# A gated recurrent layer on eight cores: gates computed in a pass over x ahead, chunks sorted by expert, the expert pair added on VectorE

### What is the reference?

```python
def layer(x):                                   # x: (8, 4096, 1024)
    xn = layernorm(x)
    # recurrent part
    key, value, query = xn @ Wk.T + bk, xn @ Wv.T + bv, xn @ Wq.T + bq
    kp = tanh(key @ Wkp.T + bkp) * phase_scale
    qp = tanh(query @ Wqp.T + bqp) * phase_scale
    mem_r = cumsum(value * cos(kp)) ; mem_i = cumsum(value * sin(kp))   # within 64 rows
    ret = (mem_r * cos(qp) + mem_i * sin(qp)) / sqrt(1024)
    s = xn + layernorm(ret, ln_g, ln_b) @ Wo.T + bo
    # gate: 64 experts of 1024 x 1024, chosen for each chunk of 128 rows
    proj = mean_over_chunk(xn) @ hyperplanes                            # 6 numbers
    e1 = sum((proj > 0) * 2**i) ; e2 = e1 ^ (2 ** argmin(abs(proj)))
    g = silu(0.5 * (xn @ E[e1] + xn @ E[e2]))
    return x + s * g
```

### Which lines change?

Before the loop, all 32 chunks of x are loaded once for their statistics. TensorE forms each chunk's column sums of the normalized rows (a product of the rows' 1/std with x, four chunks in four groups of 32 columns), transposes them, and VectorE finds both experts of all 32 chunks at once. It sorts the chunks by (odd expert, even expert) and writes three lists of indices: for the x rows, for the expert rows, and for the output rows. Where a chunk has the same expert as its predecessor in the same place, the index lies outside the bounds, and the load moves nothing. The loop runs over the sorted chunks; x is loaded a second time, and the output stored, by indirect transfers from GpSimd. The expert buffers are now four (a pair for either half of the columns), VectorE adds a pair into one of two bf16 buffers, and TensorE makes 8 matmuls in place of 16. ScalarE normalizes the rows into bf16, which are transposed as bf16, and it adds the rounding constant for the phase, so that VectorE takes one pass in place of two. The gate product comes three steps after the phases instead of two; the load of a pair is issued when the pair two steps ahead of it has been added.

```diff
-        ew = [sb(f"ew{k}", [128, NJ * 512], BF16) for k in range(NSL)]      # NSL = 6
+        ew = [sb(f"ew{k}", [128, NJ * 512], BF16) for k in range(4)]
+        sm = [sb(f"sm{k}", [128, NJ * 512], BF16) for k in range(2)]
...
+        # xp: 16 places for the first pass: xb, W["wv"], xnT, km
+            for c in range(NC):                                   # SyncE
+                if c >= NXP and c % 4 == 0:
+                    s.wait_ge(p_sum, (c - NXP) // 4 + 1)
+                s.dma_start(out=xp[c % NXP], in_=x_h[c * 128:(c + 1) * 128, :]
+                            ).then_inc(d_xp[c % NXP], 16)
...
+            def gather(hc):                                       # GpSimd
+                p, k = hc // 2, hc % 2
+                for x in range(2):
+                    q = 4 * p + 2 * x + k
+                    g.indirect_dma_start(
+                        out=ew[2 * k + x][:], out_offset=None, in_=ew_h,
+                        in_offset=IndirectOffsetOnAxis(eidx[:, q:q + 1], 0),
+                        element_offset=0, bounds_check=bc_reg,
+                        oob_is_err=False).then_inc(d_ew[2 * k + x], 16)
...
+                hc = n - OLAG
+                if 0 <= hc < NHC:
+                    g.wait_ge(v_out, hc + 1)
+                    store(hc)                                     # indirect, by oi
+                    if hc % 2 == 1 and hc // 2 + NX < NC:
+                        load_x(hc // 2 + NX)                      # indirect, by xi
+                if 2 <= n < NHC:
+                    g.wait_ge(v_sum, n - 1)
+                    gather(n)
...
+            def chunk_sums(gr):                                   # TensorE
+                t.wait_ge(g_rstd, gr + 1)
+                if gr > 0:
+                    t.wait_ge(a_row, gr)
+                for half, bank in ((0, E_ps), (1, O_ps)):
+                    for q in range(4):
+                        c = 4 * gr + q
+                        i = t.matmul(bank[32 * q:32 * q + 32, :],
+                                     rstd_c[:, c:c + 1].broadcast_to([128, 32]),
+                                     xp[c % NXP][:, half * 512:half * 512 + 512],
+                                     start=True, stop=True)
+                i.then_inc(p_sum, 1)
...
+            fold(0, wkp_sb, wk_sb, d_wk, 0, 16)
...
+            bias_rows(1, wqp_sb)
+            chunk_sums(0)
+            bias_cols(1)
+            for gr in range(1, 4):
+                chunk_sums(gr)
+                chunk_sums_T(gr - 1)
+            fold(1, wqp_sb, wq_sb, d_wq, 0, 8)
+            for gr in range(4, NGRP):
+                chunk_sums(gr)
+                chunk_sums_T(gr - 1)
+            chunk_sums_T(NGRP - 1)
+            t.matmul(T_ps[:, 0:6 * NC], ones_f[:], Gr[:], start=True, stop=True
+                     ).then_inc(p_gate, 1)
+            fold(1, wqp_sb, wq_sb, d_wq, 8, 16)
...
-                    for ex in range(2):
-                        q = slot(2 * hc + ex)
-                        t.wait_ge(d_ew[q], 16 * ((2 * hc + ex) // NSL + 1))
-                        for j in range(NJ):
-                            i = t.matmul(E_ps[:, :], xnT_of(hc // 4, j, h),
-                                         ew[q][:, j * 512:(j + 1) * 512],
-                                         start=(ex == 0 and j == 0),
-                                         stop=(ex == 1 and j == NJ - 1))
-                        i.then_inc(p_E, 1)
+                    t.wait_ge(v_sum, hc + 1)
+                    for j in range(NJ):
+                        i = t.matmul(E_ps[:, :], xnT_of(hc // 4, j, h),
+                                     sm[hc % 2][:, j * 512:(j + 1) * 512],
+                                     start=(j == 0), stop=(j == NJ - 1))
+                    i.then_inc(p_E, 1)
...
+            def norm(G):                                          # ScalarE
+                s.activation(out=xnb[G % 2][:], in_=xb[c % NX][:, jg * 512:(jg + 1) * 512],
+                             func=AF.Identity, scale=rstd[:, c:c + 1],
+                             bias=nmurs[:, c:c + 1]).then_inc(a_xn, 1)
...
+                    s.activation(out=km[:], in_=u_b, func=AF.Identity,
+                                 bias=magic[:]).then_inc(a_km, 1)
...
-                    at_k = own.inc(v.tensor_scalar(out=w1, in0=u_b, scalar1=MAGIC,
-                                                   scalar2=MAGIC, op0=ALU.add,
-                                                   op1=ALU.subtract))
-                    own.tell(v.tensor_tensor(out=w1, in0=w1, in1=u_b, op=ALU.subtract),
+                    own.tell(v.scalar_tensor_tensor(out=w1, in0=km[:], scalar=MAGIC, in1=u_b,
+                                                    op0=ALU.subtract, op1=ALU.subtract),
                              v_r, n + 1)
...
+                hc = n - SLAG                                     # VectorE, SLAG = 2
+                if 0 <= hc < NHC:
+                    k = hc % 2
+                    for x in range(2):
+                        v.wait_ge(d_ew[2 * k + x], 16 * (hc // 2 + 1))
+                    if hc >= 2:
+                        v.wait_ge(p_E, hc - 1)
+                    own.tell(v.tensor_tensor(out=sm[k][:], in0=ew[2 * k][:],
+                                             in1=ew[2 * k + 1][:], op=ALU.add), v_sum, hc + 1)
```

More of the change, by code:

```diff
@@ L24 @@
 NX = 8
[L25 to L28, removed]
+NXP = 16
+NGRP = NC // 4
+SLAG = 2
+ELAG = 3
+OLAG = 5
+LAST = NSTEP + OLAG
 MAGIC = 1.5 * 2.0 ** 23
@@ L236, in xnT_of, with chunk_of_stats @@
             return xnT[t % 3][:, j * ROWS + h * 128:j * ROWS + (h + 1) * 128]
-        def sync_program(s):
[L239 to L245, removed]
+        def chunk_of_stats(n):
+            if n >= 5 and n % 4 in (1, 2):
+                c = 2 * ((n - 5) // 4) + (1 if n % 4 == 2 else 0)
+                return c if c < NC else None
+            return None
+        def sync_program(s):
             s.dma_start(out=cols[:], in_=cols_h).then_inc(d_const, 16)
@@ L248, in sync_program @@
             s.dma_start(out=tab[:], in_=tab_h.ap()[:]).then_inc(d_const, 16)
-            s.wait_ge(d_wk[3], 16)
-            load_x(2)
-            s.wait_ge(d_wq[3], 16)
+            s.dma_start(out=ident[:], in_=ident_h.ap()[:]).then_inc(d_id, 16)
             s.dma_start(out=bo_b[:], in_=bo_h.broadcast_to([128, D])).then_inc(d_bo, 16)
[L253 to L268, removed]
+            s.wait_ge(d_wk[1], 16)
+            for c in range(NC):
[3 more added lines that the diff above has]
+                            ).then_inc(d_xp[c % NXP], 16)
         def gpsimd_program(g):
@@ L272, in gpsimd_program @@
             g.reg_mov(bc_reg, 64 * 2 * 128 - 1)
[L273 to L289, removed]
+            g.reg_mov(xr_reg, S - 1)
+            g.reg_mov(or_reg, 2 * S - 1)
+            for j in range(NJ):
+                g.dma_start(out=wo_f[j], in_=wo_h[j * 128:(j + 1) * 128, :]).then_inc(d_wo, 16)
             for hh in range(2):
@@ L328, in gpsimd_program, with load_x @@
-            for i in range(NSL):
-                gather(i)
-            done = NSL
+            load_wq(0)
+            load_wq(1)
+            for gr in range(NGRP):
+                row_stats(gr)
+                if gr == 5:
+                    load_wq(2)
+                    load_wq(3)
+            g.wait_ge(p_sum, 7)
+            g.dma_start(out=W["wv"][:], in_=w_h["wv"]).then_inc(d_w["wv"], 16)
+            def load_x(c):
+                g.indirect_dma_start(
+                    out=xb[c % NX][:], out_offset=None, in_=x_h,
+                    in_offset=IndirectOffsetOnAxis(xi[:, c:c + 1], 0),
+                    element_offset=0, bounds_check=xr_reg,
+                    oob_is_err=False).then_inc(d_x[c % NX], 16)
@@ L331, in gpsimd_program @@
+            g.wait_ge(v_xi, 1)
+            g.wait_ge(p_sum, 8)
+            for c in range(4):
+                load_x(c)
+            g.wait_ge(v_eidx, 1)
+            g.wait_ge(p_fold, 32)
+            gather(0)
+            load_x(4)
+            gather(1)
+            for c in range(5, NX):
+                load_x(c)
             for n in range(LAST):
-                if n % 2 == 0 and (n + 6) // 2 < NC:
-                    row_stats((n + 6) // 2)
                 c = chunk_of_stats(n)
@@ L359, in transposes @@
                 for b in range(4):
[L360 to L361 removed]
+                    i = t.transpose(T_bf[:, b * 128:(b + 1) * 128],
+                                    xnb[G % 2][:, b * 128:(b + 1) * 128], ident_b[:])
                 i.then_inc(p_T, 1)
[L364 to L374 removed]
             def bias_rows(w, wp):
@@ L389, in bias_rows, with fold @@
                 i.then_inc(p_bcol, 1)
-            def fold(w, wp, wn, landed):
-                for m in range(16):
+            def fold(w, wp, wn, landed, m0, m1):
+                for m in range(m0, m1):
                     q = 16 * w + m
@@ new lines, in chunk_sums_T @@
+            def chunk_sums_T(gr):
+                t.wait_ge(a_row, gr + 1)
```

(219 more changed lines are left out.)

489 lines of the change are left out of this document (193 added, 296 removed).

### What does the profiler show before the change?

The page is one execution under the profiler, slowest core; times in us unless marked ns, Lnnn a source line. Parts: engine busy times, 40 slices in busy tenths (PEclk is TensorE's granted clock), DMA queues, the critical chain, the costliest instruction groups (busy, mean ns, idle before and its releaser), DMA issues.

```text
span 1059.4 us, 18366 instructions; the slowest of 8 cores (1046.3 to 1059.4 us)
## 1 busy us (share of the span) xinstructions
PE 861.0 (81%) x5736; PEld 546.7 (52%) x5736; DVE 799.0 (75%) x1316; ACT 565.6 (53%) x1345; POOL 254.8 (24%) x283
## 2 busy tenths in 40 slices
PE   1999579887878888887778788889888787888865
PEld 1445457554555555554545554555555555555532
DVE  3017878987878888787977889787878797887864
ACT  2123367665655666565655555665656465566530
POOL 5010214232222304041312213050323222031200
PEclk9999879998988999999998898998989999899988
DMA  7999895999999999999999999999999999999992
GB/s 130 174 235 189 162 164 78 179 177 185 176 187 177 177 189 181 186 179 181 184 181 178 179 178 180 187 180 184 184 182 180 177 178 177 178 167 176 168 178 77
DMA packets 36095, 184.30 MB, mean 174 GB/s; under 512 B 4384, under 2 KB 4512, under 8 KB 18976
## 3 DMA queue, kind: packets, MB, share of 16 engines
q0 software_dynamic: 21456, 148.91, 87.0%
q1 hardware_dynamic: 14544, 34.22, 10.3%
HBM read 311.04 MB, written 16.78 MB: 309 GB/s over the span
## 4 chain that ended last, share of the span: by engine, by line
DMA 65%; PE 12%; issue 10%; DVE 8%; ACT 2%; POOL 2%; DVEq 0%; POOLq 0%; ACTq 0%
DMA ew<-ew,idx 64%; PE E_ps L505 4%; PE K_ps L400 2%; PE Q_ps L400 2%; PE V_ps L400 2%; DMA ew<-wkp 2%; DVE work L843 1%; POOL ew L322 1%; PE K_ps L475 1%; DVE work L897 1%; DVE wo_sb L792 1%; DVE yb L912 1%; DVE work L824 1%; ACT work L564 1%; ACT work L572 1%
## 5 line engine op out<-in xcount | busy, mean ns | idle before, releaser
L505 PE MATMUL E_ps<-ew,xnT 128*128 128x512 bf16 x1024 | 280.6, 425 | 150.2 <-DMA ew<-ew,idx 149.9
L322 POOL DMA_INDIRECT ew<-ew,idx x128 | 145.7, 1138 | 612.4 <-DVE idx L711 291.9
L505 PEld LDWEIGHTS E_ps<-ew,xnT 128*128 128x128 bf16 x1024 | 103.4, 105 | 293.2 <-issue 215.3
L591 ACT ACTIVATE work<-work 128x1024 f32<-128x1024 f32 x64 | 67.7, 1057 | 155.5 <-DVE work L897 155.5
L843 DVE TENSOR_TENSOR_SCAN work<-mask,work 128x1024 f32<-128x1024 bf16 x64 | 146.2, 2284 | 2.1
L475 PE MATMUL K_ps<-xnT,wck_sb 128*128 128x256 bf16 x1024 | 138.4, 294 | 0.0
L475 PE MATMUL Q_ps<-xnT,wcq_sb 128*128 128x256 bf16 x1024 | 124.7, 276 | 0.0
L888 DVE TENSOR_SCALAR work<-work 128x1024 f32<-128x1024 f32 x64 | 44.5, 695 | 105.4 <-ACT work L572 103.9
L433 PE MATMUL O_ps<-wo_sb,retT 128*128 128x512 bf16 x512 | 121.3, 380 | 2.8 <-DVE yb L923 2.8
L475 PE MATMUL V_ps<-xnT,wv_sb 128*128 128x256 bf16 x1024 | 123.1, 274 | 0.0
L572 ACT ACTIVATE work<-work,psc 128x256 f32<-128x256 f32 x256 | 116.1, 500 | 11.8
(11 more groups left out here) (111 smaller groups left out, 1002.1 us busy)
## 6 DMA issues: line engine op xcount, KB each, us to landing
xb<-x SPq DMA_DIRECT2D x32, 512.0 KB, 19.8
out<-yb SPq DMA_DIRECT2D x64, 256.0 KB
ew<-wkp POOLq DMA_DIRECT2D x2, 1024.0 KB, 13.9
wcq_sb<-wk POOLq DMA_DIRECT2D x4, 512.0 KB, 21.0
ew<-wqp POOLq DMA_DIRECT2D x2, 1024.0 KB, 34.6
work<-wq POOLq DMA_DIRECT2D x4, 512.0 KB, 44.8
ew<-wo POOLq DMA_DIRECT2D x4, 512.0 KB
xb<-wo POOLq DMA_DIRECT2D x4, 512.0 KB
```

Source lines behind the costliest of these rows:

```text
L322: g.indirect_dma_start(out=ew[k][:], out_offset=None, in_=ew_h, in_offset=IndirectOffsetOnAxis(idx[:, i % 16:i % 16 + 1], 0), element_offs ...
L505: i = t.matmul(E_ps[:, :], xnT_of(hc // 4, j, h), ew[q][:, j * 512:(j + 1) * 512], start=(ex == 0 and j == 0), stop=(ex == 1 and j == NJ - 1))
L591: s.activation(out=u_b, in_=w1, func=AF.Abs).then_inc(a_abs, 1)
```

### What were the times without the change?

| | |
|---|---|
| measured time, median of 3 | 1043.12 us (1039.23 to 1043.29) |
| profiled execution, span of its slowest core | 1059.4 us (cores 1046.3 to 1059.4) |
| busy over the span: PE, PEld, DVE, ACT, POOL | 861.0, 546.7, 799.0, 565.6, 254.8 us |
| busy from 300 to 500 us: PE, DVE, ACT | 164.2, 159.0, 114.1 us of 200 |
| the same stretch: DMA share, granted TensorE clock | 1.02, 0.92 |
| chain that ended last: DMA, PE, issue, DVE | 65%, 12%, 10%, 8% |
| most of the chain in one group | DMA ew<-ew,idx 64% |

### What happened to the run time?

The kernel now needs 1.1% more time.

| | before | after |
|---|---|---|
| measured time, median | 1044.1 us (18 runs, 1038.6 to 1055.2) | 1053.5 us (18 runs, 1048.5 to 1063.8) |
| ratio | | 1.0109, 95% interval 1.0084 to 1.0133 |
| profiled execution, span of its slowest core | 1059.4 us | 1053.5 us |
| first key product, first scan, last scan on that core | 100.9, 123.3, 1020.1 us | 188.6, 205.0, 1011.0 us |
| mean step between the scans (63) | 14.23 us | 12.79 us |

A forecast was written before the change was run, and what follows sets the result against it. The prediction took DMA transfers to set the loop's pace, with TensorE and VectorE close behind. It summed 1043 - 109 (loop) + 87 (later start) = 1021 us, range 968 to 1080.

The forecast's parts named there:

- The delay of the start: Before the loop: first step at 175 to 230 us, likeliest 190, instead of about 103; 87 us lost.
- 53 us of statistics: Pass ahead of the loop: row statistics of x on VectorE, 53 us before the first step.
- 25 us of sorting: Ahead of the loop: sorting the chunks takes 25 us before the first step.
- a quarter of 70: Sums ahead of the loop: 64 f32 products take 70 us one by one, a quarter if their 32-column parts overlap.
- the 1.1 us for one product: Sums ahead of the loop: one f32 product of 512 columns takes up to 1.1 us.
- The step after the change: Loop: VectorE needs 11.5 us, with gaps 12.2; with uneven loads a step takes about 12.9 us.
- about 14 of 64 pairs of loads: Loop: 14 of 64 pairs of expert loads fall out by repeats; DMA per step becomes 11.9 us.
- the uneven loads: Loop: DMA takes 14.9 us where nothing repeats, and only one step of buffer evens that out; step about 12.9 us.
- The saving in the loop: Loop: 1.7 us saved in each of 64 steps, from 14.6 to about 12.9 us, 109 us in all.
- Estimates beside the path: Loop: TensorE falls to about 8.5 us a step, ScalarE stays near 8.4.
- The pair add at the f32 rate: VectorE in the loop: adding 4096 bf16 elements takes 4.3 us at this rate; 2.3 at double rate was expected.
- The named way to a slower kernel: Sums one by one (start 225 us) and unevenly spread repeats (step 13.6 us) give 1101 us; slower had chance 0.33.

### Why the forecast of a faster kernel was wrong

The main cause of the slower time is that the pass ahead delays the first step by more than the skipped loads give back. The first scan moved from 123 to 205 us, 82 us. Without the skip the changed kernel took 1129.6 us, 86 more than the kernel before, and the skip brings back 76. With the pass made over 4 of the 32 chunks it took 1004.0 us (one run, with the last half of Wq loaded earlier as well), so some 50 us of the delay are the other 28 chunks: their loads, statistics and sums, one after another ahead of the loop.

**The delay of the start: right, in part by luck.** The forecast put the first step at 190 us instead of 103. The first key product came at 188.6 instead of 100.9 us. It had allowed for 175 to 230 us, as the 64 f32 products of the sums might run one by one; they overlap (below). Its terms were near: 53 us of statistics took 48 of VectorE, 25 us of sorting took 23, and the sums kept TensorE busy for 24 us where a quarter of 70 makes 17.5. But the 1.1 us for one product was a misreading: the row counts the two passes of one product, which took 2.0 us together. And the preparation of Wo and the load of Wqp, which stand ahead of the statistics on the path, were not among its terms.

**The step after the change: right.** 12.9 us were forecast, 12.79 measured, and the reasons hold in the main: about 14 of 64 pairs of loads were expected to fall out, and 13 to 17 did (q0 moved 146.8 to 155.2 MB on the cores and 182.5 without the skip; a load is 1.05 MB). The pair add took 2.287 us where 2.3 was expected. The Trainium skill, "VectorE: DVE Perf Modes", section "The perf-mode tier table", has bf16 tensor_tensor at the double rate and 1224 ns for 2048 elements. The trace agrees: with only half of the pair added, 2048 elements took 1223 ns. The sum came nearer than its parts, which offset one another: VectorE had 11.75 us of work for 11.5, and 12.46 us with its gaps (the step with nearly all loads taken away) for 12.2, while the uneven loads added 0.3 us for 0.7.

**The saving in the loop: wrong, and this is the step that failed.** The forecast took a step of 14.6 us for the kernel before, read between 300 and 900 us, and saved (14.6 - 12.9) x 64 = 109 us; the loop gave back 76. For the middle of the loop the reading holds, but not for its first steps. The scans of the kernel before in its first ten steps, and from 300 to 900 us:

```profile
L843 DVE TENSOR_TENSOR_SCAN work<-mask,work x11: 2270/2292/2306, 123.3 to 248.5; 128x1024 f32<-128x1024 bf16 x11
L843 DVE TENSOR_TENSOR_SCAN work<-mask,work x41: 2269/2290/2297, 307.6 to 895.1; 128x1024 f32<-128x1024 bf16 x41
```

The first ten steps took (248.5 - 123.3) / 10 = 12.5 us each and the other 53 took (1020.1 - 248.5) / 53 = 14.6. The loads hardly held the first ten: TensorE waited 6.8 us for them in all, against 105.7 us from 300 to 900. In the kernel after, the first ten took 12.3 us each (205.0 to 327.8 us) and the rest 12.9. So 1.7 us a step was right for 53 steps, while the first ten had only 0.2 us each to save. Between the scans the two traces differ by 896.8 - 806.0 = 91 us, 18 less than the forecast.

The other 15 us are the execution that was read. Its slowest core took 1059 us, while the sum started from 1043, and its steps, 14.23 us in the mean, are longer than usual: three cores of the same execution with spans of 1046 to 1048 us had 14.02 to 14.06 us, and in a second profile of the kernel before, two cores with like start and end had 14.18 and 13.84 us. If start and end, 162.6 us, are kept, 1044.1 us leave (1044.1 - 162.6) / 63 = 14.0 us. The change is then 82 (start) - (14.0 - 12.8) x 63 = 76 (loop) + 3 (end) = 9 us, as measured. Too large a saving in the loop turned a loss of 9 us into a gain of 23.

**Why the loop gave no more.** The loads set the step before: the DMA engines were full, and with the skip left out the changed kernel had full DMA engines again and a step of 13.9 us, much as the kernel before. Skipping a fifth of them moved the limit to VectorE, which has 740 us of work in a loop of 806: the passes taken off it were replaced by the add. With nearly all loads taken away the time fell by only 22 us more, to 1031.8. With half of the add taken away it fell by 27 of the 68 us that VectorE was spared, and the waits for loads rose from 19 to 52 us. So both limits lie close together, and lifting one alone gives little. The add on VectorE is not the mistake: with the pair summed on TensorE again the time was 1062.5 us (ratio 1.016, interval 1.009 to 1.023, which overlaps that of the change). TensorE then delivers the key product late: ScalarE waited 150 us for it in 795 us of the loop.

**Estimates beside the path.** TensorE was put at 8.5 us a step and took 630 / 63 = 10.0: the drop of 3.5 us from 12.0 fits eight matmuls at their mean of 427 ns, but matmuls overlap, and the group's busy time of 280.6 us for 1024 is 274 ns each. ScalarE was put at 8.4 and took 9.1. Neither sets the step. The pair add at the f32 rate, which the forecast put at 4.3 us, would be 4.9 by the row it names (1.224 us for 1024 elements); the add ran at the higher rate.

**The named way to a slower kernel** was serial sums and a step of 13.6 us. Neither occurred: the sums overlapped and the step was 12.79 us. The slower time came by another way, a loop that had less to give back, which the forecast did not name.

### What carries over to other kernels?

A pass over the input ahead of the loop is paid in full before the first step, while what it saves is capped by the next engine in line: add up that engine's work after the change before counting on the bottleneck's full relief. Where two large terms nearly cancel, take the step from first to last occurrence over the whole loop, as a step read in its middle need not hold for its first steps, and scale it to the measured time, not to the profiled execution. For busy time per instruction of a pipelined engine divide the group's busy time by its count, and don't multiply its mean.

### What did the runs show of the hardware?

Four f32 products with 32 columns of weights each, for four column groups of the array, run side by side. In the kernel after they started at 147.72 to 147.74 us, and the four took 1.93 us together; in the kernel before, one full f32 product of 512 columns took 2.0 us for its two passes. The granted clock was 0.50, the lower level of 1.2 GHz, in both stretches. "TensorEngine Tiling (Array Packing)" of the Trainium skill, section "Key Properties", has tiles executing independently. The trace agrees.

An indirect load whose indices all lie outside the bounds costs GpSimd its issue all the same: the 128 issues took 1.59 us each with no load left out, 1.52 with 26 and 1.51 with 124. Its bytes are gone from the queue, which carried 182.5, 155.2 and 52.5 MB.
